# Attention's sums and turned maxima move into the ring of max products; the exponentials' products get a fourth PSUM bank

**Trace summary.** How to read it: one execution, slowest core, us unless ns; L and a number is a source line. 1 busy time by engine, 2 the same in 40 slices (tenths; PEclk the granted TensorE clock), 3 DMA queues, 4 the chain that set the end, 5 groups by cost and what they waited for, 6 DMA issues and landing times. The chain is left out here.

```text
span 2861.6 us, 48102 instructions
## 1 busy us (share of the span) xinstructions
PE 2464.7 (86%) x15160; PEld 1754.1 (61%) x15160; DVE 1853.8 (65%) x4223; ACT 1451.6 (51%) x3253; POOL 573.8 (20%) x739
## 2 busy tenths in 40 slices
PE   6699999999999998587757685999999999999970
PEld 5544444444444442476626175888899999999970
DVE  5488887886778860577653745433477777777753
ACT  3327777776667764244331102322477777777740
POOL 0001111111111111377651733700000000000017
PEclk9759999997889985688868885999999999999985
DMA  4531131112111100100001014301166566565535
GB/s 167 169 46 24 24 46 23 24 28 39 25 24 24 24 2 23 42 15 15 2 13 22 0 55 158 116 21 58 44 201 199 196 200 197 196 192 194 194 123 152
DMA packets 147133, 237.21 MB, mean 83 GB/s; under 512 B 14209, under 2 KB 82833, under 8 KB 143809
## 3 DMA queue, kind: packets, MB, share of 16 engines
q1 hardware_dynamic: 125904, 204.45, 25.8%
q0 software_dynamic: 6144, 16.79, 1.8%
q10 hardware_dynamic: 14960, 14.42, 1.5%
HBM read 174.69 MB, written 49.81 MB: 78 GB/s over the span
## 5 line engine op out<-in xcount | busy, mean ns | idle before, releaser
L659 ACT ACTIVATE probs<-ps_s 128x512 f32<-128x512 f32 (+3 forms) x1280 | 599.3, 532 | 308.4 <-PE ps_s L725 300.9
L591 DVE TENSOR_REDUCE maxes<-ps_m 128x1 f32<-128x512 f32 x768 | 502.2, 684 | 187.1 <-PE ps_m L706 183.6
L706 PE MATMUL ps_m<-k_stack,q_stack 48*128 48x512 f32 (+3 forms) x1280 | 477.9, 460 | 29.8 <-DMA k_stack<-q_k_hi 18.6
L725 PE MATMUL ps_s<-q_stack,k_stack 50*128 50x512 f32 (+3 forms) x1280 | 450.9, 454 | 18.1 <-ACT probs L659 14.2
L725 PEld LDWEIGHTS ps_s<-q_stack,k_stack 50*128 50x128 f32 x1280 | 227.2, 205 | 368.4 <-ACT probs L659 307.6
L740 PE MATMUL ps_o<-probs,v_stack 128*32 128x512 f32 (+3 forms) x2560 | 363.2, 606 | 2.9 <-POOL probs L562 0.2
L1987 ACT ACTIVATE moe_silu<-ex_ps_g 128x256 f32<-128x256 f32 (+3 forms) x376 | 157.9, 420 | 318.7 <-PE ex_ps_u L142 188.9
L706 PEld LDWEIGHTS ps_m<-k_stack,q_stack 48*128 48x128 f32 x1280 | 236.4, 204 | 103.8 <-DVE maxes L591 59.7
L562 POOL TENSOR_SCALAR_AFFINE_SELECT probs<-probs 128x128 f32<-128x128 f32 (+1 forms) x320 | 116.2, 363 | 872.0 <-ACT probs L659 872.0
L140 PE MATMUL ex_ps_y<-moe_dnh,moe_hh 128*128 128x256 f32 (+1 forms) x880 | 271.2, 308 | 0.0
L1937 DVE TENSOR_TENSOR moe_h<-moe_silu,ex_ps_u 128x256 f32<-128x256 f32 (+1 forms) x329 | 153.2, 466 | 157.9 <-ACT moe_silu L1987 154.4
(11 more groups left out here) (234 smaller groups left out, 4918.5 us busy)
## 6 DMA issues: line engine op xcount, KB each, us to landing
moe_up<-in_w_up SPq DMA_DIRECT2D x80, 768.0 KB, 6.6
moe_up<-in_w_up SPq DMA_DIRECT2D x40, 512.0 KB, 6.2
moe_dn<-in_w_down SPq DMA_DIRECT2D x40, 512.0 KB, 3.7
moe_dn<-in_w_down SPq DMA_DIRECT2D x40, 384.0 KB, 3.1
slots_in<-moe_zero SPq DMA_DIRECT2D x39, 256.0 KB, 2.1
moe_rows<-slots_in SPq DMA_DIRECT2D x39, 256.0 KB, 5.5
slots_out<-moe_y ACTq DMA_DIRECT2D x39, 256.0 KB, 6.6
q_k_hi<-qkh SPq DMA_DIRECT2D x8, 1024.0 KB, 4.2
```

Of the source, the lines that this page charges most:

```text
L591: dve.reduce_max(out, scored, AX.X).then_inc(max_used, 1)
L659: act.activation(probs[:, n % (3 * TPC), q0:], ps_s[:, n % 3, q0:], ACT.Exp, scale=SCALE)\
L706: pe.matmul(ps_m[:, (i * PT + x) % 3, 0:w], q_st[u][at:at + STACK, t * P:(t + 1) * P], k_st[u][at:at + STACK, c * CT:c * CT + w], start=Tr ...
L725: pe.matmul(ps_s[:, n % 3, q0:], k_st[u][at:at + SCORED, kt * P:(kt + 1) * P], q_st[u][at:at + SCORED, c * CT + q0:(c + 1) * CT], start=Tr ...
```

**Old kernel.**

| | us |
|---|---|
| median of 3 runs | 2855.71 |
| lowest to highest | 2850.38 to 2897.48 |
| profiled execution, own time | 2863.37 |
| its span | 2861.6 |

**Reference program.**

```python
qkv = (x @ qkv_w + qkv_b).reshape(b, s, 3, h, hd)
q, k, v = (qkv[:, :, 0], qkv[:, :, 1], qkv[:, :, 2])
logits = jnp.einsum('bqhd,bkhd->bhqk', q, k)
logits = jnp.where(causal_mask, -jnp.inf, logits) * scale
att = jax.nn.softmax(logits, axis=-1)
out = jnp.einsum('bhqk,bkhd->bqhd', att, v).reshape(b, s, d)
return out @ out_w + out_b
```

**Patch.**

`ps_f` is gone and `ps_s` has four banks. One ring of three banks (`ps_m`) now holds the max products, the turned maxima and the sums, in TensorE's order of issue; each entry waits for the reader of the entry three places earlier. VectorE's reading of the low part, the reciprocals and the normalising come one or two tiles earlier in its order, and ScalarE's reading of the turned maxima comes ahead of the exponential of that place instead of behind it.

```diff
@@ -431,6 +431,29 @@
 DIAGONALS = [x for x in range(PT) if MAX_OF[x][1] // TPC == MAX_OF[x][2]]
 assert len(SCORES) == PT and sorted(MAX_OF) == list(range(PT))
 
+
+def ring_of_maxima():
+
+    ring = []
+    for i in range(PAIRS + 1):
+        for r in range(ROUNDS):
+            if i < PAIRS:
+                ring += [("max", i * PT + r * TPC + k) for k in range(TPC)]
+            if r == 0 and i:
+                ring.append(("turned", 2 * i - 1))
+            if r == 2 and i > 1:
+                ring.append(("sums", 2 * i - 3))
+            if r == 16 and i < PAIRS:
+                ring.append(("turned", 2 * i))
+            if r == 18 and i:
+                ring.append(("sums", 2 * i - 2))
+    return ring + [("sums", HEADS - 1)]
+
+
+RING = ring_of_maxima()
+PLACE = {entry: at for at, entry in enumerate(RING)}
+BANKS = 3
+
 STACK = 3 * HD
 SCORED = STACK + 2
 HALF = P // 2
@@ -462,13 +485,10 @@
         rden = sb("rden", [P, SEQ // P, 1])
         ones = sb("att_ones", [1, CT])
         onesr = sb("att_onesr", [1, 1, CT], FR)
-        ps_m = pb("ps_m", [P, 3, CT])
-        ps_s = pb("ps_s", [P, 3, CT])
+        ps_m = pb("ps_m", [P, BANKS, CT])
+        ps_s = pb("ps_s", [P, 4, CT])
         ps_o = pb("ps_o", [P, CT])
-        ps_f = pb("ps_f", [P, CT])
         FINAL = SEQ // P * SELW
-        fin = ps_f[:, 0:FINAL].rearrange("p (j c w) -> p c j w", c=4, w=SELW)
-        turned = ps_f[0:SEQ // P, CT - P:CT]
 
         init = sem("att_init")
         ones_r = sem("att_ones_r")
@@ -490,6 +510,15 @@
         o_copied = sem("o_copied")
         fin_ps = sem("fin_ps")
         fin_used = sem("fin_used")
+
+        def bank(entry):
+            return ps_m[:, PLACE[entry] % BANKS, :]
+
+        def turned(n):
+            return bank(("turned", n))[0:SEQ // P, 0:P]
+
+        def fin(n):
+            return bank(("sums", n))[:, 0:FINAL].rearrange("p (j c w) -> p c j w", c=4, w=SELW)
 
         def home(i, side):
             return i % SETS, HALF * ((i + side) % 2)
@@ -578,7 +607,7 @@
                 def maximum(i, x):
                     side, t, c, w = MAX_OF[x]
                     dve.wait_ge(max_ps, i * PT + x + 1 + START)
-                    scored, out = ps_m[:, (i * PT + x) % 3, 0:w], maxes[:, side, t, c:c + 1]
+                    scored, out = bank(("max", i * PT + x))[:, 0:w], maxes[:, side, t, c:c + 1]
                     if x in DIAGONALS:
                         nth = DIAGONALS.index(x)
                         if i or nth >= 2:
@@ -598,21 +627,21 @@
 
                 def low(i, side):
                     dve.wait_ge(m_hi, 2 * i + side + 1 + START)
-                    dve.scalar_tensor_tensor(out=ml[:, side, :], in0=turned, scalar=-1.0, in1=mh[:, side, :].bitcast(F32),
+                    dve.scalar_tensor_tensor(out=ml[:, side, :], in0=turned(2 * i + side), scalar=-1.0, in1=mh[:, side, :].bitcast(F32),
                                              op0=ALU.mult, op1=ALU.subtract).then_inc(m_lo, 1)
 
                 def reciprocals(n):
                     dve.wait_ge(fin_ps, n + 1 + START)
                     if n:
                         dve.wait_ge(fin_used, n + START)
-                    dve.reciprocal(rden[:, :, :].rearrange("p (c j) o -> p c j o", c=4), fin[:, :, :, HD:HD + 1])\
+                    dve.reciprocal(rden[:, :, :].rearrange("p (c j) o -> p c j o", c=4), fin(n)[:, :, :, HD:HD + 1])\
                        .then_inc(own, 1)
 
                 def normalise(n):
                     dve.wait_ge(own, n + 3 + START)
                     b, h = batch_head(n)
                     dve.tensor_tensor(g.att[:, ds(b * (SEQ // P), SEQ // P), ds(h * HD, HD)]
-                                      .rearrange("p (c j) d -> p c j d", c=4), fin[:, :, :, 0:HD],
+                                      .rearrange("p (c j) d -> p c j d", c=4), fin(n)[:, :, :, 0:HD],
                                       rden[:, :, :].rearrange("p (c j) o -> p c j o", c=4).broadcast_to([P, 4, TPC, HD]),
                                       ALU.mult).then_inc(fin_used, 1)
 
@@ -624,19 +653,19 @@
                                 maximum(i, r * TPC + k)
                             if r == 0 and k == 0 and before:
                                 maximum_of_head(i - 1, 1)
-                            if r == 1 and k == 1 and before:
+                            if r == 1 and k == 0 and before:
                                 low(i - 1, 1)
+                            if r == 3 and k == 0 and old:
+                                reciprocals(2 * (i - 2) + 1)
                             if r == 3 and k == 1 and old:
-                                reciprocals(2 * (i - 2) + 1)
-                            if r == 3 and k == 3 and old:
                                 normalise(2 * (i - 2) + 1)
                             if r == 16 and k == 0 and now:
                                 maximum_of_head(i, 0)
-                            if r == 17 and k == 1 and now:
+                            if r == 17 and k == 0 and now:
                                 low(i, 0)
+                            if r == 19 and k == 0 and before:
+                                reciprocals(2 * (i - 1))
                             if r == 19 and k == 1 and before:
-                                reciprocals(2 * (i - 1))
-                            if r == 19 and k == 3 and before:
                                 normalise(2 * (i - 1))
                 for i in range(PAIRS + 1):
                     step(i)
@@ -648,7 +677,7 @@
                 def high(i, side):
                     act.wait_ge(m_turned, 2 * i + side + 1 + START)
                     act.wait_ge(mrow_in[side], i * 32 + START)
-                    act.activation(mh[:, side, :], turned, ACT.Copy, scale=-1.0).then_inc(m_hi, 1)
+                    act.activation(mh[:, side, :], turned(2 * i + side), ACT.Copy, scale=-1.0).then_inc(m_hi, 1)
 
                 def exp(p, x):
                     q0 = max(SCORES[x][2] - SCORES[x][1] * TPC, 0) * P
@@ -656,7 +685,7 @@
                     act.wait_ge(s_ps, n + 1 + START)
                     if n >= 3 * TPC and x % TPC == 0:
                         act.wait_ge(pv_done, n // TPC - 2 + START)
-                    act.activation(probs[:, n % (3 * TPC), q0:], ps_s[:, n % 3, q0:], ACT.Exp, scale=SCALE)\
+                    act.activation(probs[:, n % (3 * TPC), q0:], ps_s[:, n % 4, q0:], ACT.Exp, scale=SCALE)\
                        .then_inc(p_ready, 1)
 
                 def copy_first(p, group):
@@ -676,16 +705,16 @@
                     now, before, old = i < PAIRS, 0 < i, 1 < i
                     for r in range(ROUNDS):
                         for k in range(TPC):
+                            if r == 1 and k == 0 and before:
+                                high(i - 1, 1)
+                            if r == 17 and k == 0 and now:
+                                high(i, 0)
                             if before:
                                 exp(i - 1, r * TPC + k)
                             if r == 1 and k == 0 and old:
                                 copy_second(i - 2)
-                            if r == 1 and k == 0 and before:
-                                high(i - 1, 1)
                             if r >= 5 and r % 4 == 1 and k == 0 and before:
                                 copy_first(i - 1, r // 4 - 1)
-                            if r == 17 and k == 0 and now:
-                                high(i, 0)
                 act.wait_ge(init, 8 + START)
                 for i in range(PAIRS + 1):
                     step(i)
@@ -695,23 +724,30 @@
             def _(pe):
                 pe.wait_ge(init, 8 + START)
                 pe.wait_ge(own, 2 + START)
+
+                def bank_is_free(entry):
+                    if PLACE[entry] >= BANKS:
+                        kind, n = RING[PLACE[entry] - BANKS]
+                        if kind == "max":
+                            pe.wait_ge(max_used, n + 1 + START)
+                        elif kind == "turned":
+                            pe.wait_ge(m_lo, n + 1 + START)
+                        else:
+                            pe.wait_ge(fin_used, n + 1 + START)
 
                 def scores_for_max(i, x):
                     side, t, c, w = MAX_OF[x]
                     u, at = home(i, side)
                     if x == FIRST[side]:
                         pe.wait_ge(stack_in[2 * (i % 2) + side], (i // 2 + 1) * LOADS + START)
-                    if i * PT + x >= 3:
-                        pe.wait_ge(max_used, i * PT + x - 2 + START)
-                    pe.matmul(ps_m[:, (i * PT + x) % 3, 0:w], q_st[u][at:at + STACK, t * P:(t + 1) * P],
+                    bank_is_free(("max", i * PT + x))
+                    pe.matmul(bank(("max", i * PT + x))[:, 0:w], q_st[u][at:at + STACK, t * P:(t + 1) * P],
                               k_st[u][at:at + STACK, c * CT:c * CT + w], start=True, stop=True).then_inc(max_ps, 1)
 
```

(31 more changed lines are left out.)

**Predicted.** In attention, TensorE's in-order products wait for VectorE's maxima and readings. Costs of 20 to 40 and 0 to 13 us, against a 16 us gain, gave 4 to 37, taken as +25: 2880 us, range 2840 to 2930.

**Effect.** The edit cost 3.5% of the run time.

The changed kernel took 2967.75 us (median of 5 runs, 2936.18 to 2974.89) against 2859.47 us for the kernel before in the same series: a ratio of 1.0351, 95% interval 1.0301 to 1.0401. It is slower by 3.5%. The ratios and means leave out executions more than 1.5% above the fastest of their kernel, which ran at a lower clock.

The account below looks back on a forecast made before the run.

Parts of the forecast that it names:

- the loss at the third max product after sums: In attention after sums, TensorE waits for the normalising: third max product loads about 2.5 us after the block began.
- the sums more than the turned maxima: Ring entries in attention: waits after 32 sums cost 20 to 40 us, waits after turned maxima 0 to 13 us.
- VectorE was nearly full: VectorE, nearly full, had paid for reciprocal and normalise before, so each of 32 sums counts only 0.6 to 1.3 us.
- the 1.27 us of a plain round: In a plain attention round at full clock, the fourth max product loaded 1.27 us into the block.
- the 0 to 13 that were allowed for: Turned maxima hold a bank until the low part is read: 0 to 0.4 us, 32 times, 0 to 13 us.
- 4 to 37 us: Sum of the costs after sums and turned maxima in attention, with the fourth bank's gain; taken as +25 us.
- eight more would cost some 60 us: TensorE's clock: stalls could bring more half-clock stretches; eight more would cost some 60 us.
- the 25 us that were predicted for everything: The whole change in attention: a net +25 us, taken from the sum of 4 to 37 us.
- another wait would end the block at nearly the same time: In a plain attention round, three max banks still end the block at about 620.0 despite the fourth exponentials' bank.
- 16 us to be had: Fourth bank gains only where ScalarE is behind, roughly 5 of 20 rounds: about 0.2 us each, 16 us over 16 pairs.

Follow-up runs that it names:

- the turned maxima apart: The change with turned maxima in a bank of their own, sums still in the ring, exponentials' products on three banks: 2970.80 us, 1.0341 against before.
- the first four experiments: Ring with three exponential banks, sums in their own bank, turned maxima in their own bank, spare products in the ring's waits; kernel before beside them: 2872.05 us.

**Why the prediction was wrong in size.**

**The main cause.** The kernel became 3.5% slower because the third max product after each head's sums now waits until VectorE has normalised that head, behind two maxima. That stops TensorE for up to 1.6 us, 29 times and 41.5 us in all, and the mean granted clock falls with it, from 0.878 to 0.850. The wait is enough: with the sums in a bank of their own the kernel took 2892.87 us, 0.55% over before, and with only this wait added to that kernel 2991.99 us, 4.6% over. It is also needed: with the ring and the fourth bank kept, and VectorE's readings of sums and low parts moved ahead of the maxima, the kernel took 2832.52 us, 0.9% less than before.

**The direction and the place were right.** The prediction put the loss at the third max product after sums and reckoned 2.5 us from the block's start to its load; the trace has 2.31 us from the first max product to the third. Of the two kinds of entry it gave the sums more than the turned maxima (20 to 40 us against 0 to 13). With the sums apart the loss left was 0.55%; with the turned maxima apart it was 3.4%.

**A size at the top of its span: how much of the wait VectorE absorbs.** The prediction said that VectorE was nearly full and had paid for the readings before, and so took 0.6 to 1.3 us for each of 32 sums, 20 to 40 us. The block grew from 1.70 to 2.97 us in the pair of blocks compared, 1.27 us; 29 sums have such a block behind them, so that by estimate they cost 37 us. VectorE absorbed next to nothing of the wait: 2.5 us less the 1.27 us of a plain round, both from the prediction's own reading, is already 1.2 us. VectorE was not full either: it had idle time of 187.1 us ahead of its plain maxima before, and 268.2 us after. The waits after turned maxima came to 13.5 us, the top of the 0 to 13 that were allowed for. The range for all waits together, 4 to 37 us, still holds what remains at equal clock (below).

**The step that failed: the clock stood as a doubt beside the sum, not as a term in it.** That stalls could bring more stretches at half clock, and that "eight more would cost some 60 us", was named and left out of the predicted 2880 us and out of the range's end at 2930. By estimate it is the larger part. Runs of one kernel differ by their clock: before, 2852.57 us at 0.885 and 2888.66 at 0.869; after, 2936.18 at 0.861 and 2974.89 at 0.843. Both give about 22 us for 0.01 of mean clock. The clock went from 0.878 to 0.850, worth about 60 us of the 91 us between the means (2868.9 and 2960.3; the runs of the kernel before are those beside the first four experiments, whose clocks are on record); about 31 us remain at equal clock. That remainder is near the 25 us that were predicted for everything.

The two profiled executions give a smaller share for the clock. Half-clock time in attention grew by about 135 us there. In the kernel before, 25 us at half clock hold 105 matmuls and 25 us at full clock 153, so that this costs about 42 us; with 37 us for the longer blocks it makes 79, where attention took 76 us more. So the clock took between half and two thirds of the loss, by these estimates.

The Trainium skill bears on this in "TensorE: Matmul & The Clock Gate", section "A second HAM failure mode: psum-queue depth-cycling": a kernel that cycles through PSUM banks can idle briefly between groups of matmuls so often that the clock swings between its two levels. The trace agrees in outline: stands of 1.6 us after sums, and over attention a mean clock of 0.83 instead of 0.89. The runs bear it out only in part: with those stands filled by spare products the clock over attention was still 0.81.

**What the fourth bank gave.** The prediction held that another wait would end the block at nearly the same time, with 16 us to be had. TensorE's waits for the exponentials did go from 14.2 us to none, and its waits for maxima rose from 4.0 to 26.5 us. The ring with three banks for the exponentials took 3010.33 us (4.4% over before) and with four 2967.75 (3.5%): the bank is worth something near 0.9 points, with intervals that overlap. At least part of that is clock (0.835 and 0.850).

**What stays open.** Why the clock falls more often with these waits is not shown. Idle time of TensorE is at most a part of it. In the kernel with the ring and three banks for the exponentials, six spare products in each wait after sums and two after turned maxima took TensorE's idle time in these waits from 53.7 to 8.8 us. That raised the mean clock from 0.835 to 0.859 and took 49 us off the mean time, which stayed at 2956.7 us. In the kernel before, without any of these waits, the clock also fell only behind sums, 9 times in attention instead of 17. Whether the rest comes from the longer rounds or from the kind of products in them was not tried.

**What to carry to other kernels.**

A shared ring of PSUM banks ties the producer to the slowest reader of any entry: before an entry with another reader is put in, count, in the reader's own order of work, what stands ahead of that reading, and compare it with the time the producer takes to come round. If the reading can go first in the reader's order, the shared ring costs little: here moving it turned 3.5% slower into 0.9% faster. Where rows show TensorE at two clock levels already, put the clock into the sum of a new wait as a term of its own: here, by estimate, it was one to two times the wait itself.

**What the runs showed of the hardware.**

- With unchanged code the time follows the mean granted clock closely: 2852.57 us at 0.885 to 2888.66 us at 0.869 before the change, about 22 us for 0.01.
- Stands of TensorE of only up to 1.6 us, twice in a pair of heads, went with a mean granted clock over attention that fell from 0.89 to 0.83. With only such a wait added to the kernel with the sums in a bank of their own, the mean clock of the whole kernel went from 0.875 to 0.842, each in its own series.
- The falls to half clock in attention began 3 to 7 us behind the start of a block of sums in every kernel traced, also before the change, where TensorE was busy for 4.68 of the 5 us around such a block.
- More work on TensorE made the kernel faster: with 6 or 2 spare products in each of these waits the kernel with the ring and three banks for the exponentials went from a mean of 3005.6 us to 2956.7 us. TensorE's idle time in these waits went from 53.7 to 8.8 us, though the clock in attention still was 0.81 and not 0.89.
